# The first expert layer's scatter: eight zeroed regions instead of one accumulating residual

## What was changed

The first stage writes zeros from a zeroed buffer over eight regions in DRAM, each as large as the residual. Each expert's scatter then writes its rows into its own region, without adding. At the start of the expert stage the residual is loaded back on chip. Behind each expert, from the first to the seventh, SyncE loads that expert's region in eight pieces through a ring of six buffers, and VectorE adds each piece to the residual: four adds in each turn of its loop from the ninth on, and the rest behind the loop. The region of the last expert is loaded and added by the second layer, batch by batch, ahead of the statistics of its layer norm.

```diff
+def in_batch(rows, n):
+
+    return rows[n * SEQ:(n + 1) * SEQ, :].rearrange("(p i) d -> p i d", i=TILES)
+
+
+def load_last_region(sp, T, last_region, n):
+
+    if n >= 2:
+        sp.wait_ge(T.region_added, n - 1)
+    sp.dma_start(T.addend[n % 2][:], in_batch(last_region, n)).then_inc(T.addend_loaded[n % 2], 16)
...
+            def fill_regions(b):
+
+                row = sp.snap(SEQ * b)
+                for region in regions:
+                    sp.dma_start(region[bass.ds(row, SEQ), :].rearrange("(p i) d -> p (i d)", i=TILES), nothing[:])\
+                        .then_inc(regions_filled, 16)
+
             def step(b, has_make, has_attend, has_close):
                 if has_make:
                     if not (isinstance(b, int) and b == BATCH - 2):
...
 
                         sp.wait_ge(make_done, MAKES * (b + 1) + PAIRS)
                         load_x(sp, src)
+                    fill_regions(b + 1)
...
+            pool.memset(nothing[:], 0.0).then_inc(nothing_made, 1)
...
+    ADDENDS = 6
+    FULL_AFTER = EXPERTS - REGIONS
+    ADD_AFTER = 8
...
-            for e in range(EXPERTS):
+            def load_weights(e):
                 parity = e % 2
                 wait(sp, y_read, PER_EXPERT * (e - 1))
                 sp.dma_start(b1_sb[parity][:], b1[e]).then_inc(w_loaded[parity], 16)
                 sp.dma_start(w1_sb[parity][:], w1[e]).then_inc(w_loaded[parity], 16)
                 sp.dma_start(w2_sb[parity][:], w2[e].rearrange("(f p) d -> p f d", p=128)).then_inc(w_loaded[parity], 16)
                 sp.dma_start(b2_sb[parity][:], b2[e].partition_broadcast(128)).then_inc(w_loaded[parity], 16)
-            for r in range(RING):
-                sp.wait_ge(scattered[r], 64 * (GROUPS // RING))
-            load_residual(sp, T, h2_rows, 0, T.h3_loaded[0])
+
+            def wait_landed(e):
+                for G in range(PER_EXPERT * e, PER_EXPERT * (e + 1)):
+                    sp.wait_ge(scattered[G % RING], 64 * (G // RING + 1))
+
+            for e in range(2):
+                load_weights(e)
+            for n in range(BATCH):
+                sp.dma_start(T.resid[:, n * TILES:(n + 1) * TILES, :], in_batch(h2_rows, n)).then_inc(resid_loaded, 16)
+            for e in range(EXPERTS - 1):
+                if e + 2 < EXPERTS:
+                    load_weights(e + 2)
+                if e >= FULL_AFTER:
+                    wait_landed(e)
+                    for n in range(BATCH):
+                        piece = BATCH * (e - FULL_AFTER) + n
+                        wait(sp, added, piece - ADDENDS + 1)
+                        sp.dma_start(addend[piece % ADDENDS][:], in_batch(regions[e - FULL_AFTER], n))\
+                            .then_inc(addend_loaded[piece % ADDENDS], 16)
+            wait_landed(EXPERTS - 1)
+            load_last_region(sp, T, regions[REGIONS - 1], 0)
...
             def scatter(G):
 
-                if G and G % PER_EXPERT == 0:
-                    for last in range(G - PER_EXPERT, G):
-                        pool.wait_ge(scattered[last % RING], 64 * (last // RING + 1))
+                e = G // PER_EXPERT
                 pool.wait_ge(y_scaled, G + 1)
                 for i in range(GROUP):
                     pool.indirect_dma_start(
-                        out=h2_rows[:, :], out_offset=bass.IndirectOffsetOnAxis(ap=ids_out[:, G % RING, i:i + 1], axis=0),
-                        in_=ys[:, G % RING, i, :], in_offset=None, compute_op=ALU.add).then_inc(scattered[G % RING], 16)
+                        out=regions[e % REGIONS][:, :], out_offset=bass.IndirectOffsetOnAxis(ap=ids_out[:, G % RING, i:i + 1], axis=0),
+                        in_=ys[:, G % RING, i, :], in_offset=None).then_inc(scattered[G % RING], 16)
...
+            def add(piece):
+
+                n = piece % BATCH
+                batch = T.resid[:, n * TILES:(n + 1) * TILES, :]
+                if piece == 0:
+                    dve.wait_ge(resid_loaded, 16 * BATCH)
+                wait(dve, added, piece - BATCH + 1)
+                dve.wait_ge(addend_loaded[piece % ADDENDS], 16 * (piece // ADDENDS + 1))
+                dve.tensor_tensor(batch, batch, addend[piece % ADDENDS][:], ALU.add).then_inc(added, 1)
+
             for G in range(GROUPS + LOOK_AHEAD):
                 if G < GROUPS:
                     if G % PER_EXPERT == 0:
...
                     find(G)
                 if G >= LOOK_AHEAD:
                     scale(G - LOOK_AHEAD)
+                half = G - ADD_AFTER - PER_EXPERT * FULL_AFTER
+                if half >= 0:
+                    for piece in range(BATCH // 2 * half, BATCH // 2 * (half + 1)):
+                        add(piece)
+            for piece in range(BATCH // 2 * (GROUPS + LOOK_AHEAD - ADD_AFTER - PER_EXPERT * FULL_AFTER), BATCH * (REGIONS - 1)):
+                add(piece)
+            dve.wait_ge(added, BATCH * (REGIONS - 1))
...
-        load_residual(sp, T, h3_rows, 1, h3_loaded[1])
+        load_last_region(sp, T, last_region, 1)
         sp.dma_start(moe_rows[EXPERTS * REGION:EXPERTS * REGION + 128, :], T.blank[:]).then_inc(blanks_stored, 16)
         store_split(sp, 0, 1)
         load_stack(sp, 0, 1, 0)
         sp.wait_ge(stack_loaded[0], 96)
         for which in range(2):
             load_stack(sp, 0, which, 1)
-        for n in range(2, BATCH):
-            load_residual(sp, T, h3_rows, n, h3_loaded[2])
+        for n in range(2, 4):
+            load_last_region(sp, T, last_region, n)
         for b in range(1, BATCH):
             for which in range(2):
                 store_split(sp, b, which)
             for g in range(2):
                 for which in range(2):
                     load_stack(sp, b, which, g)
+            if b + 3 < BATCH:
+                load_last_region(sp, T, last_region, b + 3)
...
         def prepare_stats(b):
+            batch = T.resid[:, TILES * b:TILES * (b + 1), :]
+            dve.wait_ge(T.addend_loaded[b % 2], 16 * (b // 2 + 1))
+            dve.tensor_tensor(batch, batch, T.addend[b % 2][:], ALU.add).then_inc(T.region_added, 1)
+            dve.drain()
             wait(dve, xn_ready, 2 * b)
```

More of the change, by code:

```diff
@@ L44 @@
 SLOT_TILES = CAPACITY // 128
+REGIONS = 8
 SEARCH_BITS = 30
@@ L83, in constants @@
     T.expert_of, T.row_of = row("expert_of", MAX_TILES, I32), row("row_of", MAX_TILES, I32)
-    T.h3_loaded = [ctx.enter_context(nc.semaphore(f"h3_loaded_{n}")) for n in range(3)]
-    return T
-def load_residual(sp, T, rows, n, semaphore):
-    sp.dma_start(T.resid[:, n * TILES:(n + 1) * TILES, :],
-                 rows[n * SEQ:(n + 1) * SEQ, :].rearrange("(p i) d -> p i d", i=TILES)).then_inc(semaphore, 16)
+    T.addend = [ctx.enter_context(nc.sbuf_tensor(f"addend_{n}", [TILE, TILES, D], F32)) for n in range(2)]
+    T.addend_loaded = [ctx.enter_context(nc.semaphore(f"addend_loaded_{n}")) for n in range(2)]
+    T.region_added = ctx.enter_context(nc.semaphore("last_region_added"))
+    return T
+def in_batch(rows, n):
[4 more added lines that the diff above has]
+    sp.dma_start(T.addend[n % 2][:], in_batch(last_region, n)).then_inc(T.addend_loaded[n % 2], 16)
 def late_weights(nc, ctx, T):
@@ L158, in conv_and_causal_attention @@
 def conv_and_causal_attention(nc, T, x, conv_w, conv_b, wq, bq, wk, bk, wv, bv, gamma, beta, wr,
-                              h2_rows, x2_rows, logits_rows, a1, f1):
+                              h2_rows, x2_rows, logits_rows, regions, a1, f1):
     with ExitStack() as ctx:
@@ L217, in conv_and_causal_attention @@
         rs3 = sb("rs3", [TILE, TILES])
+        nothing = sb("nothing", [TILE, TILES * D])
         ps = ctx.enter_context(nc.psum_tensor("ps", [128, 8, 512], F32))
@@ L251, in conv_and_causal_attention @@
         x2_ready = sem("x2_ready")
+        nothing_made, regions_filled = sem("nothing_made"), sem("regions_filled")
         h2_stored, x2_stored, logits_stored = sem("h2_stored"), sem("x2_stored"), sem("logits_stored")
@@ L303, in step @@
                                  T.resid[:, bass.ds(tile, TILES), :]).then_inc(h2_stored, 16)
+            sp.wait_ge(nothing_made, 1)
             step(-1, True, False, False)
@@ L316, in _ @@
             sp.wait_ge(logits_stored, 16 * BATCH)
+            sp.wait_ge(regions_filled, 16 * REGIONS * BATCH)
         @block.tensor
@@ L898, in _, with experts_by_token_choice @@
             dve.drain()
-def experts_by_token_choice(nc, T, x2_rows, h2_rows, w1, b1, w2, b2):
+def experts_by_token_choice(nc, T, x2_rows, h2_rows, regions, w1, b1, w2, b2):
     GROUP = 4
@@ L932, in experts_by_token_choice @@
         ys = sb("c_ys", [128, RING, GROUP, D])
+        addend = [sb(f"c_addend_{n}", [TILE, TILES, D]) for n in range(ADDENDS)]
         ps = ctx.enter_context(nc.psum_tensor("c_ps", [128, 8, 512], F32))
@@ L947, in experts_by_token_choice @@
         y_done, y_read, y_scaled = sem("c_y_done"), sem("c_y_read"), sem("c_y_scaled")
+        resid_loaded = sem("c_resid_loaded")
```

(24 more changed lines are left out.)

## The program it belongs to

```python
h = L0_tok(x)                                        # convolution, to (8, 750, 128)
h = h + L0_attn(layernorm(h))                        # causal attention
h = h + L0_ffn(layernorm(h))                         # the layer that the change touches
h = h + L1_attn(layernorm(h))
h = h + L1_ffn(layernorm(h))

def L0_ffn(x):
    probs = softmax(x_flat @ Wr, axis=0)
    vals, idx = top_k(probs.T, 1024)                 # per expert
    hid = gelu(x_flat[idx] @ W1 + b1)
    out_e = hid @ W2 + b2
    return zeros_like(x_flat).at[idx.reshape(-1)].add((vals[..., None] * out_e).reshape(-1, D))
```

## The kernel as it stood

| | |
|---|---|
| median of 3 runs | 1063.57 us (1061.91 to 1064.26) |
| the profiled execution, its time and span | 1063.5 us, span 1061.7 us |
| TensorE busy | 811.9 us (76%) |
| VectorE busy | 551.9 us (52%) |
| ScalarE busy | 534.9 us (50%) |
| GpSimd busy | 456.0 us (43%) |
| DMA | 78.79 MB, mean 74 GB/s |
| DMA share in 60 to 120, 375 to 450, 640 to 980 us | 0.23, 0.41, 0.39 |
| granted TensorE clock in the same stretches | 0.97, 0.98, 0.95 |

### Its profile

The page is one execution under the profiler, slowest core; times in us unless marked ns, Lnnn a source line. Parts: engine busy times, 40 slices in busy tenths (PEclk is TensorE's granted clock), DMA queues, the critical chain, the costliest instruction groups (busy, mean ns, idle before and its releaser), DMA issues. The chain is left out here.

```text
span 1061.7 us, 29057 instructions
## 1 busy us (share of the span) xinstructions
PE 811.9 (76%) x10485; PEld 613.4 (58%) x10486; DVE 551.9 (52%) x2134; ACT 534.9 (50%) x1002; POOL 456.0 (43%) x454
## 2 busy tenths in 40 slices
PE   3888888887211689676753599999999998279996
PEld 3777776665000356454531366677677674179996
DVE  1377666676388554333113246656566652545563
ACT  1444445553100133222212499999999997146663
POOL 2021122221200578888872222764674554524443
PEclk9899999998555599989875699999999999679999
DMA  2151111101120334433332654454354361223331
GB/s 55 44 180 45 45 30 44 42 16 39 46 7 0 85 58 78 75 67 66 42 33 53 167 147 102 92 141 122 88 140 106 83 142 32 66 80 93 90 93 35
DMA packets 73164, 78.79 MB, mean 74 GB/s; under 512 B 19611, under 2 KB 61467, under 8 KB 73059
## 3 DMA queue, kind: packets, MB, share of 16 engines
q1 hardware_dynamic: 52675, 57.50, 20.9%
q0 software_dynamic: 19136, 17.96, 9.3%
q10 hardware_dynamic: 1248, 1.87, 0.7%
HBM read 46.89 MB, written 30.83 MB: 73 GB/s over the span
## 5 line engine op out<-in xcount | busy, mean ns | idle before, releaser
L1469 ACT ACTIVATE d_weights<-d_ps 125x750 f32<-125x750 f32 x384 | 284.8, 794 | 38.3 <-PE d_ps L1312 28.4
L1312 PE MATMUL d_ps<-d_qs,d_ks 96*32 96x375 bf16 (+1 forms) x3072 | 197.9, 329 | 13.2 <-DMA d_qs<-split_q 12.5
L1404 PE MATMUL d_ps<-d_weights,d_v_wide 125*32 125x188 f32 (+2 forms) x2944 | 192.6, 332 | 0.0
L541 POOL TENSOR_TENSOR rs<-ve,minus_half 125x6 f32<-125x6 f32 x24 | 32.5, 1354 | 201.2 <-DVE ve L591 201.2
L1404 PEld LDWEIGHTS d_ps<-d_weights,d_v_wide 125*32 125x32 f32 x2944 | 95.7, 111 | 31.1 <-issue 0.7
L985 POOL DMA_INDIRECT residual_rows<-c_ys,c_ids_out x64 | 101.9, 1592 | 24.8 <-issue 20.4
L1312 PEld LDWEIGHTS d_ps<-d_qs,d_ks 96*32 96x32 bf16 (+1 forms) x3072 | 77.2, 97 | 58.2 <-issue 20.2
L1538 POOL DMA_INDIRECT moe_rows<-d_rows,d_place x48 | 59.1, 1232 | 116.3 <-DVE d_place L1699 87.2
L974 POOL DMA_INDIRECT c_xs<-x_rows,c_ids x64 | 63.8, 997 | 80.5 <-DVE c_ids L1082 65.2
L1060 ACT ACTIVATE c_hT<-c_ps,c_b 128x512 f32<-128x512 f32 x64 | 44.0, 687 | 98.2 <-PE c_ps L1023 97.9
L1898 POOL DMA_INDIRECT out<-e_out,e_token x54 | 52.4, 970 | 76.8 <-DVE e_out L2001 75.9
(11 more groups left out here) (265 smaller groups left out, 1552.5 us busy)
## 6 DMA issues: line engine op xcount, KB each, us to landing
e_rows<-moe_rows SPq DMA_DIRECT2D x54, 128.5 KB, 2.1
split_k<-d_parts SPq DMA_DIRECT2D x8, 562.5 KB
d_ks<-split_k SPq DMA_DIRECT2D x16, 281.2 KB
d_qs<-split_q SPq DMA_DIRECT2D x15, 281.2 KB
c_w<-L_ffn_W SPq DMA_DIRECT2D x16, 256.0 KB, 3.1
split_q<-d_parts SPq DMA_DIRECT2D x7, 562.5 KB, 3.5
xpad<-x SPq DMA_DIRECT2D x16, 187.5 KB, 3.1
x_rows<-x SPq DMA_DIRECT2D x8, 375.0 KB
```

The costliest lines, as they stand in the source:

```text
L1312: mm = pe.matmul(out[c:end], lhsT[:, c:end], rhs, tile_position=(0, c), **flags)
L1404: mm = pe.matmul(ps_ao[half][32 * j:32 * j + 32, columns], v_wide[:, i, GROUP_HEADS * g + j, :], weights[:, s % WEIGHT_RING, j, columns], ...
L1469: act.activation(weights[:, s % WEIGHT_RING, 2 * u:2 * u + 2, :], ps_scores[u], ACT.Sigmoid, scale=HEAD_D ** -0.5)\
```

## Forecast, written ahead of the run

GpSimd set the expert stage's pace, TensorE close behind; after the change, SyncE's queue order decides. Expert stage 214 us against 172 (42 worse), tail 6 back, fills and second layer's adds perhaps 2: 1101 us, range 1080 to 1120.

## Timing with the edit

Run time went up by 12.9%.

The changed kernel takes 1200.68 us (median of 4 runs, 1194.1 to 1203.23) against 1062.74 us: a ratio of 1.1294, with a 95% interval of 1.1249 to 1.1339. The forecast was slower, by 38 us; it became 138.

A forecast was written before the change was run, and what follows sets the result against it.

The forecast's parts named there:

- The weights queued behind pieces that wait for adds: Expert stage: weights of experts 3 to 7 issued late, TensorE idle 9 to 10 us, five times: 47 us.
- The zero fill "in a stage with spare DMA": First stage: zero fills find spare DMA; together with the second layer's adds they cost perhaps 2 us.
- The tail, from the last scaling to the second layer: End of the expert stage: 21 us becomes about 15, 6 back.
- The rest of the expert stage: Fifteen intervals of 10 us; three groups lose about 4 us each, 12, by four adds ahead of TensorE's lookup.
- The saving on GpSimd: Expert stage scatters: plain writes take 0.970 us against 1.592, so 64 save up to 40 us of GpSimd time.
- The second layer: Second layer's adds: with the zero fills they cost perhaps 2 us.
- The lower clock after a stall: Expert stage, TensorE: a lower clock after each of five idle stretches costs 5 us more.

## Looking back

### Why the prediction had the direction and missed the size

The forecast was 1101 us; the kernel took 1200.68 us, 138 us more than before instead of 38. The step that failed is the price of the new transfers. The prediction gave the zero fills next to nothing, let the loads of the regions keep up with VectorE, and took the landing of an expert's weights from a queue with nothing ahead of them.

Two causes make up nearly all of the 138 us. The larger is that the new transfers are cut in 125 partitions: they run at 117 to 126 GB/s with 0.32 of the DMA engines busy, on the one queue that also carries the stores and weights that the other engines wait for. With only the fills cut in 128 partitions the kernel took 1159.16 us, with only the loads of the regions and the residual cut in 112 and 13 it took 1164.68: 41.5 and 36.0 us less. The other cause is that an expert's weights are issued behind pieces (batches of a region, 375 KB each) that wait for VectorE to add earlier ones. With only the weights issued ahead of those pieces the kernel took 1146.99 us, 53.7 less. With all three, and nothing else changed, it took 1067.45 us. The bytes are not the cause, for that version moves as many.

- **The weights queued behind pieces that wait for adds: right in mechanism, too small in size.** The prediction read from the diff that TensorE would stand idle five times, from the end of a group's outputs until weights land that are issued only after two later adds. That is what the trace shows, five stalls and no more. It priced one at 9 to 10 us (the terms it names add up to 8.7); they are 75.7 / 5 = 15.1 us. The terms for scaling, adds and issue were about right (outputs end at 462.45 us, the last weight issue at 468.68: 6.2 us against 5.6). The mis-sized term is the landing, taken as 3.1 us from the kernel before: from the last issue to the first matmul it was 8.9 us. The 3.1 had been measured in a queue with nothing ahead; here two pieces of about 3 us each were issued just before the weights. With the pieces split over more engines the stalls fell to 11.4 us each.

- **The zero fill "in a stage with spare DMA", priced with the second layer's adds at 2 us: wrong, and the largest single miss.** The kernel reached its first scaling 41.7 us later. The busy share of 0.23 in the profile before looked like room. It is a mean over 16 engines, and a transfer of 125 partitions fills no more than 0.32 of them. A batch of fills, eight times 375 KB, takes about 25 us of a 30 us period at 120 GB/s (an estimate from these rates), the stores and loads of the same stage queued behind it, and VectorE waited 44.5 us for the store that frees its buffer. The same zeros cut in 128 partitions moved at 389 GB/s, and the first scaling was back within 2 us of its old time. The rate could have been read beforehand: the kernel before moves its residual in 125 partitions at 116 GB/s and a share of 0.29.

- **The tail, from the last scaling to the second layer, predicted to shrink by 6 us: wrong.** It grew from 22.1 to 41.8 us. The prediction gave no working for its 15 us; with twelve adds left at its 1 us each they fit only if no add waits for its piece. The adds came every 3.08 us, the time of one 375 KB piece at that rate. With the loads cut in 112 and 13 partitions the tail was 21.0 us.

- **The rest of the expert stage: about right.** The prediction gave fifteen intervals 10 us each, 5 us for the clock, and 12 us for three groups in which four adds stand on VectorE ahead of the lookup of ids that TensorE waits for. Between the first and the last scaling lie 243.1 us. TensorE's waits for these lookups took 22.9 us against 12.5 before, 10.4 more. Without these 10.4 and the 75.7 of stalls 157 us are left, against 155.

- **The saving on GpSimd: right in kind, smaller than priced, and used up.** The prediction took 0.97 us for a scatter without addition from another plain scatter, up to 40 us in all. The median was 0.98 us where the accumulating one took 1.57, but 20 of the 64 took 1.42 to 1.46 us, all of them beside VectorE's adds, and the saving was 101.9 - 72.7 = 29.2 us. Nor did it show in the time: with the three edits the stretch from first to last scaling took 171.8 us, as before the change, and TensorE waited 31.6 us for lookups. With the adds cut to one of 128 columns as well it waited 10.0 us for them, the stretch took 155.8 us, and the whole kernel ran in 1047.56 us, 1.1% below the kernel before. That is as much as any version showed, and this one leaves out nearly all of the sum.

- **The second layer: about right.** With its eight adds it took 3.1 us longer.

- **The lower clock after a stall, priced at 5 us in all without a row: seen, not isolated.** After 15 us of idle time the granted clock was 0.50 of full speed, the lower of its two levels, from 477 to 481 us, and 1.00 from 483 on. The first pair of hidden matmuls took 2.05 us, a pair of the same group 6 us later 1.02. The two large matmul groups together were busy 144.4 us, against 137.6 before; what of this reached the time no run shows.

Added up: 41.7 ahead of the first scaling, 71.2 between the scalings, 19.7 in the tail and 3.1 in the second layer make the 135.7 us between the two profiled spans. The prediction had 42 between the scalings, -6 for the tail, and 2 for the first stage and the second layer together.

### What to carry to other kernels

Before you call a queue free because the DMA share is low, look at the shape of what is to run on it: find a transfer of the same number of partitions in the trace and take its rate; here 125 partitions gave 117 to 126 GB/s, and 128, or 112 and 13, made nearly all of the engines busy (a share of 0.95 and more). On one queue, whose transfers are issued in the order of the program, a load that waits for a consumer must not stand ahead of a load that is needed sooner, and a landing time taken from an empty queue is only a lower bound once something stands ahead (3.1 us became 8.9 here). Work moved off a saturated engine is won only if the engine that takes it over has time at that point of its program, not only on average.

### What the runs showed of the hardware that was not expected

- Issuing itself takes long while earlier transfers of the queue are still in hand. SyncE spent 11.07 us on the one store of the residual, which took 2.3 to 2.6 us before the change and 2.4 to 2.8 once the fills were cut in 128 partitions. Eight fills took it 13.6 to 15.8 us, and 6.2 to 6.8 us (once 9.8) in 128 partitions.

- The scatters slow down beside VectorE's adds. In the changed kernel (timeline):

```profile
490.48 3.56 DVE L1151 TENSOR_TENSOR resid<-resid,c_addend 125x768 f32<-125x768 f32 x4
490.84 1.46 POOL L1031 DMA_INDIRECT region<-c_ys,c_ids_out  x1 [4.05 <-DVE c_ys L1140]
492.61 1.42 POOL L1031 DMA_INDIRECT region<-c_ys,c_ids_out  x1 [0.30 <-issue]
...
495.85 0.97 POOL L1031 DMA_INDIRECT region<-c_ys,c_ids_out  x1 [0.31 <-issue]
```

The two that lie wholly beside the adds take 1.46 and 1.42 us, one after them 0.97. With the fills and loads recut and the weights issued earlier, again 20 of the 64 scatters took 1.42 to 1.46 us; when then the adds alone were cut to one of 128 columns, one scatter took more than 1.3 us. So the adds slow the scatters, by about 0.45 us each. The Trainium skill, "SBUF — State Buffer", section "Who interferes with whom", says that a VectorE operation on two tensors with both inputs in SBUF contends with GpSimd's reads. The trace fits that, but the same section infers that such an operation does not hold up the building of DMA descriptors, and these scatters are held up. By what mechanism, no run shows.
